# A 256-byte scratch write behind each gather of an embedding-interaction kernel

## The edit

One statement is added behind each gather on GpSimd: a write of zeros, 256 bytes in each of 128 partitions, to a scratch tensor that nothing reads. Each of the 104 writes has a place of its own.

```diff
+PACE = 256
@@
         gathered = sb("gathered", [P, NF, D])
+        pace = sb("pace", [P, TILES * NF, PACE], mybir.dt.uint8)
@@
                             out=gathered[:, s, :], out_offset=None, in_=tables,
                             in_offset=bass.IndirectOffsetOnAxis(ap=rows[:, t, s:s + 1], axis=0),
                         ).then_inc(group_in[g], 16)
+                        nc.gpsimd.memset(pace[:, t * NF + s, :], 0)
```

## The program it belongs to

```python
h = jax.nn.relu(dense @ dw1 + db1)
dense_emb = jax.nn.relu(h @ dw2 + db2)
sparse_emb = emb_tables[f_ids, sparse_idx]            # 26 rows of 64 floats a sample
emb = jnp.concatenate([dense_emb[:, None, :], sparse_emb], axis=1)
inter = jnp.einsum('bfd,bgd->bfg', emb, emb)
pairs = inter[:, iu0, iu1]
z = jnp.concatenate([emb.reshape(emb.shape[0], -1), pairs], axis=1)
z = jax.nn.relu(z @ ow1 + ob1)
z = jax.nn.relu(z @ ow2 + ob2)
z = jax.nn.relu(z @ ow3 + ob3)
return z @ ow4 + ob4
```

## Where the time went without the edit

| what | value |
|---|---|
| time, median of 3 (lowest, highest) | 199.81 us (197.98, 202.2) |
| the profiled execution: time, span | 197.42 us, 195.6 us |
| mean granted TensorE clock | 0.843 of full speed |
| busy: TensorE, GpSimd, ScalarE, VectorE | 64%, 51%, 25%, 21% |
| gathers: busy, mean of one | 98.4 us, 946 ns, 104 of them |
| queue of the gathers, share of the 16 DMA engines | 20.1% |

### One profiled run, no edit

How to read it: one execution, slowest core, us unless ns; L and a number is a source line. 1 busy time by engine, 2 the same in 40 slices (tenths; PEclk the granted TensorE clock), 3 DMA queues, 4 the chain that set the end, 5 groups by cost and what they waited for, 6 DMA issues and landing times.

```text
span 195.6 us, 2964 instructions
## 1 busy us (share of the span) xinstructions
PE 124.5 (64%) x1300; PEld 70.9 (36%) x1300; DVE 41.7 (21%) x98; ACT 49.4 (25%) x101; POOL 98.8 (51%) x109
## 2 busy tenths in 40 slices
PE   1500492359997620469993912699969674459995
PEld 0000241155643410355632401547435153427543
DVE  2200004057001040147001040480010206280011
ACT  0420400447002300447006003480021324280011
POOL 3777777205777777017777773057777770000000
PEclk9999998555899995557999695559999999559999
DMA  5999533100233323101333332002333231000000
GB/s 155 395 365 356 97 26 27 18 3 13 27 25 27 27 27 27 10 3 27 27 27 27 27 26 21 3 13 26 28 26 26 26 27 7 7 0 3 0 0 0
DMA packets 4575, 9.79 MB, mean 50 GB/s; under 512 B 2065, under 2 KB 2065, under 8 KB 3922
## 3 DMA queue, kind: packets, MB, share of 16 engines
q0 software_dynamic: 3328, 3.41, 20.1%
q1 hardware_dynamic: 1010, 5.30, 6.7%
q10 hardware_dynamic: 224, 0.89, 1.6%
HBM read 9.59 MB, written 0.00 MB: 49 GB/s over the span
## 4 chain that ended last, share of the span: by engine, by line
POOL 36%; PE 32%; issue 18%; DMA 6%; DVE 4%; ACT 2%; POOLq 0%
POOL gathered L204 36%; PE acc L236 12%; PE inter L246 7%; PE acc L257 6%; DMA gathered<-tables,rows 5%; PE bank_a L274 2%; PE bank_b L274 2%; PE turned L224 1%; DVE emb L407 1%; DVE emb L406 1%; DMA idx_raw<-idx 1%; ACT emb L333 1%; ACT emb L332 1%; PE bank_c L265 1%; ACT z3t L359 0%
## 5 line engine op out<-in xcount | busy, mean ns | idle before, releaser
L204 POOL DMA_INDIRECT gathered<-tables,rows x104 | 98.4, 946 | 61.4 <-issue 30.5
L236 PE MATMUL acc<-w,emb 128*128 128x512 f32 x104 | 59.4, 731 | 9.2 <-ACT emb L333 9.2
L236 PEld LDWEIGHTS acc<-w,emb 128*128 128x128 f32 x104 | 31.6, 312 | 32.2 <-issue 14.4
L224 PE MATMUL turned<-small,gathered 128*128 128x128 f32 x52 | 10.8, 334 | 36.4 <-DMA gathered<-tables,rows 34.6
L344 ACT ACTIVATE pairs<-inter 28x108 f32<-28x108 f32 (+3 forms) x64 | 23.0, 359 | 16.6 <-PE inter L246 15.9
L177 DVE COPY pairs<-inter 28x108 f32<-28x108 f32 (+3 forms) x64 | 22.9, 357 | 14.2 <-PE inter L246 13.4
L257 PE MATMUL acc<-w,pairs 128*128 128x512 f32 x56 | 24.7, 592 | 0.0
L332 ACT ACTIVATE emb<-turned 128x512 f32<-128x512 f32 x8 | 8.8, 1095 | 58.4 <-PE turned L224 58.4
L224 PEld LDWEIGHTS turned<-small,gathered 128*128 128x128 f32 x52 | 7.3, 167 | 42.7 <-DMA gathered<-tables,rows 20.6
L246 PE MATMUL inter<-emb 64*28 64x28 f32 x1024 | 13.8, 222 | 13.1 <-issue 9.2
L406 DVE COPY emb<-turned 128x512 f32<-128x512 f32 (+1 forms) x8 | 5.9, 735 | 68.4 <-PE turned L224 68.4
(11 more groups left out here) (44 smaller groups left out, 26.2 us busy)
## 6 DMA issues: line engine op xcount, KB each, us to landing
w<-w SPq DMA_DIRECT2D x5, 1024.0 KB, 14.5
gathered<-tables,rows POOLq DMA_INDIRECT x104, 3.3
small<-small_pack ACTq DMA_DIRECT2D x1, 706.5 KB, 6.6
dense_sb<-dense_pack ACTq DMA_DIRECT2D x1, 160.5 KB, 3.2
idx_raw<-idx SPq DMA_DIRECT2D x1, 39.0 KB, 2.9
idx_raw<-idx SPq DMA_DIRECT2D x1, 13.0 KB, 1.9
out<-y SPq DMA_DIRECT2D x1, 2.0 KB
```

The source lines that it names most:

```text
L204: pool.indirect_dma_start(out=gathered[:, s, :], out_offset=None, in_=tables, in_offset=bass.IndirectOffsetOnAxis(ap=rows[:, t, s:s + 1], ...
L224: mm = nc.tensor.transpose(turned[g % 2][:, (c - c0) * P:(c - c0 + 1) * P], gathered[:, 2 * c:2 * c + 2, :].rearrange("p f d -> p (f d)"), ...
L236: nc.tensor.matmul(acc[:], emb[:, :, place(2 * c)], w[:, c, :], start=(c == 0), stop=False)
```

## Timing with the edit

Change in run time: +8.9%.

The kernel became slower: 216.24 us in the median of 10 runs (215.5 to 217.81), against 199.68 us for the kernel before in the same comparison (197.57 to 202.71). The ratio is 1.0891, with a 95% interval of 1.0842 to 1.0941. The medians take in slow executions, here three of the kernel before at over 202 us; without them the means are 216.43 and 198.72 us, 17.7 us apart, and these make the ratio. The profiled execution took 215.65 us, its span is 213.8 us.

A forecast was written before the change was run, and what follows sets the result against it. The prediction took GpSimd's gather issue to bound three of four tiles. Serial writes of 0.37 us, 100 of them less 0.9 us of slack, add 36 us to 199.8 us: 236 us, range 213 to 247.

The forecast's parts named there:

- GpSimd's issue sets the pace, and not the transfers: Gathers on GpSimd follow each other every 1.25 us and bound three of four tiles; transfers land about 3.3 us after issue.
- all four tiles pay, the last one less its slack: 25 writes a tile lie on the path in tiles 0 to 2; tile 3's 25 count too, less about 0.9 us.
- the write is serial "with the gap of 0.30 us unchanged": Between two gathers on GpSimd, each write adds its full 0.37 us: 100 x 0.37 - 0.9 = 36 us.
- the slope of 1.07 ns an element: For the GpSimd memset of 256 elements: 0.10 + 255 x 1.07 ns = 0.37 us, by the iota's slope.
- The rival that the write hides in the gap: Memset runs inside GpSimd's 0.30 us gap, period stays 1.25 us, kernel stays at 200 us; within 2% had chance 0.09.
- The branch of 216 us: If GpSimd writes the bytes four at a time, 64 steps give 0.17 us a write and 216 us; no separate chance.

## Looking back

### Why the prediction was right about the path and wrong about the cost of a write

**The main cause.** The kernel became 16.56 us slower in the median because the write stands between two gathers on GpSimd, the engine whose issue of gathers sets the length of every tile. It lengthened the period, the time from the start of one gather to the start of the next, from 1.249 to 1.442 us (averages of tiles 1 to 3), 25 times in each of four tiles: 100 x 0.193 = 19.3 us. Of this the last tile's slack, the time by which its last gather can come later without TensorE waiting for it, takes 0.67 us. The profiled span grew by 18.2 us. With the same writes placed behind each tile's last gather, where GpSimd waits for the interactions, the kernel took 198.57 us, a ratio of 1.0037 (0.997 to 1.0103) to the kernel before.

**That GpSimd's issue sets the pace, and not the transfers: right.** A gather landed 3.3 us after its issue in the median, before and after, so a lower rate of issue gained nothing there.

**That all four tiles pay, the last one less its slack: right.** From first to last gather the tiles grew by 4.82, 4.79, 4.81 and 4.82 us. The slack was estimated at 0.9 us, from 3.3 us to land, and was 0.67 us: the time from the start of the last gather to the transpose that needs it went from 4.22 to 3.55 us.

**That the write is serial "with the gap of 0.30 us unchanged": wrong, and the step that failed.** The prediction added the write's full length to the old period, the 0.30 us that GpSimd idles between two gathers included: 100 x 0.37 us, which less the slack gave 236 us. Two things were off. The write took 0.328 us and not 0.37, since the slope of 1.07 ns an element, taken from an instruction that fills a tensor with indices (the iota), was too steep: it is 0.82 ns by the writes of 4 and 256 elements (0.121 and 0.328 us). That is some 4 us of the miss. The larger part, 0.135 us x 100 = 13.5 us, is the gap. It did not stay at 0.30 us: 0.165 us are left of it behind the write. With four bytes written in place of 256, the write took 0.121 us and the gap 0.19 us, together 0.30 us once more, and the period was 1.256 us on average. So in these runs the 0.30 us acts as a delay that runs from the end of the last gather and lets a write run beside it. The period is described by the gather's 0.95 us plus the larger of 0.30 us and (write + 0.165 us): 1.25, 1.28, 1.44 and 1.66 us for writes of 0.121, 0.168, 0.328 and 0.541 us. The traces have 1.256, 1.280, 1.442 and 1.656 us.

**The rival that the write hides in the gap: right in part.** The prediction named it as the way to no slowdown, with the condition that the write runs inside the gap of 0.30 us, and gave a time within 2% of the old one a chance of 0.09. About 0.135 us of each write did hide there, and the rest, 0.193 us, is the growth of the period. A write of four bytes (0.121 us) hid almost whole.

**The branch of 216 us: met by luck.** The prediction also gave 216 us, for the case that the bytes are written four at a time in 0.17 us, with the gap unchanged. Both parts of that are wrong, in opposite directions: the write took 0.328 us, and the gap shrank. When the same bytes were written as 64 words, a write did take 0.168 us, and the span grew by only 2.3 us.

The Trainium skill, in "GPSIMD Engine Reference", section 3.1, gives 1.03 cycles an element for loops with at most two operations an element, and its section 1 a clock of 1.2 GHz; an estimate from these two is 0.86 ns an element. The measured 0.82 ns agrees with it to some 5%.

**What stays open.** What GpSimd does in the 0.30 us after a gather, and in the 0.165 us after a write, no run shows; only that a write fits beside the first. Nor was it tried whether other instructions than such a write do.

### What to carry to other kernels

An instruction set between two others on one engine costs the growth of the period, not its own length: ask what part of an existing gap it can run beside, and before a forecast work out both the case in which gap and instruction add and the case in which only the longer counts. Where an engine's issue sets the pace, place side work in a wait that the profile shows; here 6.66 us of writes a tile went into a wait of 9.5 us at no measurable cost. When GpSimd must fill bytes with zeros, try wider elements: four-byte words took half the time here.

### What was not expected of the hardware

The gap ahead of a gather on GpSimd depends on what stands before it: 0.30 us behind a gather, 0.16 to 0.17 us behind writes of 0.168, 0.328 and 0.541 us, 0.19 us behind one of 0.121 us.

Writes that follow each other on GpSimd overlap: 26 of them, each with a duration of 332 ns in its row, took 6.66 us when they stood in a row, which is (6.66 - 0.33) / 25 = 0.25 us from one to the next. So the sum of their durations, 26 x 0.332 = 8.63 us, is too high there by 2.0 us a tile. The Trainium skill, "GPSIMD Engine Reference", section 2.1, says that each of the engine's cores goes on to the next instruction once its own share is done; the 0.25 us agree with that, but do not show it.

A filling of zeros on GpSimd goes by elements: 256 bytes took 328 ns as bytes and 168 ns as words.
